# Delta from VectorE dots and a DRAM broadcast, and TensorE transposes in the last group, in a sequence layer on 8 cores

### Which function is being tuned?

```python
xn = _layernorm(x, norm1_w, norm1_b)
gate, gate_gate = jnp.split(xn @ gate_w + gate_b, 2, axis=-1)      # then silu of both
u  = xn * gate @ state_w + state_b
Bm = gate_gate @ state_w + state_b
delta = softplus(jnp.mean(xn @ state_w + state_b, axis=-1, keepdims=True))
y = _selective_scan(jnp.exp(-delta), delta * Bm * u)               # h = dA * h + dBu
x = x + y @ out_w + out_b
x = x + gelu(_layernorm(x) @ mlp_w1 + mlp_b1) @ mlp_w2 + mlp_b2
...
z = _layernorm(x)                                                  # LayerNorm 3
x = x + (silu(z @ w_gate.T / 127) * (z @ w_up.T / 127)) @ w_down.T / 127
```

### What does the change do?

From group 5 on, delta is no longer a TensorE product. Once, in group 3's MLP 2, TensorE turns the column means into rows (`mean_row`) and VectorE writes them back into `WMB`. VectorE then multiplies each group's normalised rows by them and sums over the features, four dots a group; ScalarE and VectorE form delta and its decay for 4 tokens on each partition (`DTOK`, 8 columns), and ScalarE's queue writes them to DRAM and reads them back to all partitions (`DAB`, which holds `DBC` and `ABC`). In the last group, the rows of LayerNorm 3 are transposed by TensorE: the first half before MLP 2's last weight pair, the second half after seven of the eight gate/up pairs of the FFN's first half.

```diff
+    s_delta = nc.dram_tensor("s_delta", [1, 2 * G], F32, kind="Internal").ap()
...
+        DAB = sb("DAB", 2 * G)
+        DBC, ABC = DAB[:, 0:G], DAB[:, G:2 * G]
+        DOTS = [FS[1][:, :].bitcast(BF16), FS[2][:, :].bitcast(BF16)]
...
+            def mean_row():
+                for k in range(KD):
+                    ins = t.matmul(ps[5 + k // 4][:, k % 4 * P:(k % 4 + 1) * P], WMB[:, k * P:(k + 1) * P], IDB[:, :],
+                                   start=True, stop=True)
+                    if k % 4 == 3:
+                        ins.then_inc(p_wm, 1)
...
+            def last_z_transposes(half, banks):
+                for i in range(2):
+                    tau = 2 * half + i
+                    t.wait_ge(a_z, 4 * LAST + tau + 1)
+                    for c in range(KD):
+                        ins = t.transpose(pt[banks[i]][:, c * P:(c + 1) * P],
+                                          HA[:, tau * D + c * P:tau * D + (c + 1) * P], IDB[:, :])
+                    ins.then_inc(p_zT, 1)
...
                         for tp in range(2):
-                            for _ in tm_half("M2", g, h, 8, p_m2, p_m2w, bank_wait, hid_wait, (tp,)):
-                                pass
+                            for jj in tm_half("M2", g, h, 8, p_m2, p_m2w, bank_wait, hid_wait, (tp,)):
+                                if tp == 1 and jj == 6:
+                                    last_z_transposes(0, (0, 1))
...
-                        if 0 < g < NG - 1 and h == 0 and jj == 0:
+                        if 0 < g < NPE - 1 and h == 0 and jj == 0:
                             t.wait_ge(a_g, 16 * (g + 1) + 16)
                             delta(g + 1, XT)
+                            if g == NPE - 2:
+                                mean_row()
...  last_ffn_up
+                    if 14 <= i < 16:
+                        t.wait_ge(a_zT, i - 11)
...
-                    t.wait_ge(d_zl[half], 32)
+                    t.wait_ge(a_zT, 2 * half + 2)
...
+                        if half == 0 and m == 6:
+                            t.wait_ge(a_fg, 24 * LAST + 4)
+                            t.wait_ge(v_h, 24 * LAST + 4)
+                            last_z_transposes(1, (6, 7))
...  ScalarE
+            def token_delta(g):
+                ac.wait_ge(v_p0, g + 1)
+                ac.activation(DLN[:, :], DPRE[:, :], AF.Abs).then_inc(a_dl, 1)
+                ...
+                ac.activation(DTOK[:, NT:2 * NT], DTOK[:, 0:NT], AF.Exp, scale=-1.0).then_inc(a_dl, 1)
+                ac.wait_ge(a_dl, 4 * g + 4)
+                ac.dma_start(out=s_delta.rearrange("o (a p) -> p (o a)", p=P), in_=DTOK[:, :],
+                             allow_slow_non_contiguous=True).then_inc(d_dout, 16)
+                ac.wait_ge(d_dout, 16 * (g - NPE + 1))
+                ac.wait_ge(v_sc, 8 * g)
+                ac.dma_start(out=DAB[:, :], in_=s_delta.broadcast_to([P, 2 * G])).then_inc(d_din, 16)
...
-                    last_ln3_apply()
-                    last_ffn_gate()
+                    last_ln3_apply(0)
+                    evict_last_zT(0, (0, 1))
+                    last_ln3_apply(1)
+                    last_ffn_gate(range(7))
+                    evict_last_zT(1, (6, 7))
+                    last_ffn_gate(range(7, KF + NHALF))
...  VectorE, end of ln1
+                if g >= NPE:
+                    dv.wait_ge(v_h, 24 * (g - 1))
+                    dv.wait_ge(v_wm, 2)
+                    for tau in range(NT):
+                        ...
+                        dv.scalar_tensor_tensor(DOTS[tau % 2], hats[:, tau * D:(tau + 1) * D], 1.0, WMB[:, :], ALU.mult,
+                                                ALU.mult, accum_out=DSUM[:, tau:tau + 1]).then_inc(v_dot, 1)
+                    dv.wait_ge(v_dot, 4 * (g - NPE) + 4)
+                    dv.tensor_scalar(DPRE[:, :], DSUM[:, :], DB[:, 1:2], None, ALU.add).then_inc(v_p0, 1)
...  scan
+                if g >= NPE:
+                    dv.wait_ge(d_din, 16 * (g - NPE + 1))
```

More of the change, by code:

```diff
@@ L144, in build_program @@
         FS = [sb(f"FS{i}", G) for i in range(3)]
-        DBC = sb("DBC", G)
-        ABC = sb("ABC", G)
+        DAB = sb("DAB", 2 * G)
+        DBC, ABC = DAB[:, 0:G], DAB[:, G:2 * G]
+        DOTS = [FS[1][:, :].bitcast(BF16), FS[2][:, :].bitcast(BF16)]
+        DSUM, DPRE, DLN, DTOK = sb("DSUM", NT), sb("DPRE", NT), sb("DLN", NT), sb("DTOK", 2 * NT)
         N1W, N1B = sb("N1W", D), sb("N1B", D)
@@ L174, in sem @@
             return E(nc.semaphore(name))
-        p_xT, p_x2T, p_dl = sem("p_xT"), sem("p_x2T"), sem("p_dl")
+        p_xT, p_x2T, p_dl, p_wm = sem("p_xT"), sem("p_x2T"), sem("p_dl"), sem("p_wm")
+        v_wm, v_dot, d_dout, d_din = sem("v_wm"), sem("v_dot"), sem("d_dout"), sem("d_din")
         p_g, p_s, p_o, p_m1 = sem("p_g"), sem("p_s"), sem("p_o"), sem("p_m1")
@@ L193, in build_program @@
         d_sw = [sem(f"d_sw{i}") for i in range(4)]
-        d_zl = [sem(f"d_zl{i}") for i in range(2)]
+        p_zT, a_zT = sem("p_zT"), sem("a_zT")
         d_yl = [sem(f"d_yl{i}") for i in range(NT + 1)]
@@ L465, in tm_half @@
                     yield jj
+            def last_z_transposes(half, banks):
[6 more added lines that the diff above has]
+                    ins.then_inc(p_zT, 1)
             def mlp2(g):
                 def bank_wait(i):
-                    if 0 < g < NG - 1 and i == 7:
+                    if 0 < g < NPE - 1 and i == 7:
                         t.wait_ge(v_p0, g + 2)
+                    elif g == NPE - 2 and 5 <= i < 7:
+                        t.wait_ge(v_wm, i - 4)
                     elif 0 < g < NG - 1:
@@ L497, in bank_wait @@
                 def bank_wait(i):
-                    if i >= 8:
+                    if 14 <= i < 16:
+                        t.wait_ge(a_zT, i - 11)
+                    elif i >= 8:
                         t.wait_ge((a_fg, v_h)[i % 2], 24 * LAST + (i - 8) // 2 + 1)
-                    else:
+                    elif i >= 2:
                         t.wait_ge(v_m2, 8 * LAST + i + 1)
                 for half in range(2):
-                    t.wait_ge(d_zl[half], 32)
+                    t.wait_ge(a_zT, 2 * half + 2)
                     for m in range(NHALF):
@@ L586, in evict_gate @@
                 for i in groups:
+                    if g >= NPE and i == 8:
+                        ac.wait_ge(v_dot, 4 * (g - NPE + 1))
                     ac.wait_ge(p_g, 16 * g + i + 1)
@@ L607, in decay @@
                 ac.activation(ABC[:, :], DBC[:, :], AF.Exp, scale=-1.0).then_inc(a_dl, 1)
+            def token_delta(g):
+                ac.wait_ge(v_p0, g + 1)
+                ac.activation(DLN[:, :], DPRE[:, :], AF.Abs).then_inc(a_dl, 1)
+                ac.wait_ge(a_dl, 4 * g + 1)
+                ac.activation(DLN[:, :], DLN[:, :], AF.Exp, scale=-1.0).then_inc(a_dl, 1)
+                ac.wait_ge(a_dl, 4 * g + 2)
+                ac.activation(DLN[:, :], DLN[:, :], AF.Ln, bias=1.0).then_inc(a_dl, 1)
+                ac.wait_ge(v_d, g + 1)
+                ac.activation(DTOK[:, NT:2 * NT], DTOK[:, 0:NT], AF.Exp, scale=-1.0).then_inc(a_dl, 1)
[5 more added lines that the diff above has]
+                ac.dma_start(out=DAB[:, :], in_=s_delta.broadcast_to([P, 2 * G])).then_inc(d_din, 16)
             def carry_out(g, cs):
@@ L637, in transpose_z, with last_ln3_apply, evict_last_zT, last_ffn_gate @@
                 ac.dma_start_transpose(BT3[:, :, tau * P:(tau + 1) * P],
[L638 to L651, removed]
+                                       HB[:, tau * D:(tau + 1) * D]).then_inc(d_zT, 16)
+            def last_ln3_apply(half):
+                ac.wait_ge(v_ln3, LAST + half + 1)
+                for tau in (2 * half, 2 * half + 1):
+                    ac.activation(HA[:, tau * D:(tau + 1) * D], X[LAST % 3][:, tau * D:(tau + 1) * D], AF.Identity,
+                                  scale=R3[:, tau:tau + 1], bias=NB3[:, tau:tau + 1]).then_inc(a_z, 1)
+            def evict_last_zT(half, banks):
+                for i in range(2):
+                    tau = 2 * half + i
+                    ac.wait_ge(p_zT, tau + 1)
+                    ac.activation(BT3[:, :, tau * P:(tau + 1) * P],
+                                  pt[banks[i]].rearrange("p (k t) -> p k t", k=KD), AF.Identity).then_inc(a_zT, 1)
+            def last_ffn_gate(qs):
+                for q in qs:
                     ac.wait_ge(p_f, 48 * LAST + 2 * q + 1)
@@ L710, in _ @@
                     evict_gate(g + 1, range(16))
-                    delta(g + 1)
-                    decay(g + 1)
+                    if g + 1 < NPE:
+                        delta(g + 1)
+                        decay(g + 1)
+                    else:
+                        token_delta(g + 1)
                 if g + 1 < NG:
@@ L802, in ln1 @@
                 normalise(g, x, AG1, r[:, 4:8], N1W, N1B, hats, v_xh)
+                if g >= NPE:
+                    dv.wait_ge(v_h, 24 * (g - 1))
+                    dv.wait_ge(v_wm, 2)
```

(24 more changed lines are left out.)

### What does the profiler show before the change?

The page is one execution under the profiler, slowest core; times in us unless marked ns, Lnnn a source line. Parts: engine busy times, 40 slices in busy tenths (PEclk is TensorE's granted clock), DMA queues, the critical chain, the costliest instruction groups (busy, mean ns, idle before and its releaser), DMA issues.

```text
span 4979.6 us, 63580 instructions; the slowest of 8 cores (4972.2 to 4979.6 us)
## 1 busy us (share of the span) xinstructions
PE 4921.1 (99%) x23104; PEld 2250.6 (45%) x23104; DVE 1824.2 (37%) x2928; ACT 1084.1 (22%) x1654; POOL 125.5 (3%) x241
## 2 busy tenths in 40 slices
PE   7999999999999999999999999999999999999989
PEld 3444444444444444444444444444444444444445
DVE  6244341433414335143441524424144342443411
ACT  3222213222122211222112131121311213122121
POOL 0111110000000000000000000000000000000000
PEclk9999999999999999999999999999999999999999
DMA  9989989988764756648566575755757566575563
GB/s 243 177 144 190 167 166 231 182 219 211 199 193 142 198 149 166 190 129 218 141 177 175 144 205 143 183 166 149 202 144 186 159 159 194 144 186 143 161 157 123
DMA packets 374460, 865.69 MB, mean 174 GB/s; under 512 B 184592, under 2 KB 184720, under 8 KB 369936
## 3 DMA queue, kind: packets, MB, share of 16 engines
q1 hardware_dynamic: 179520, 697.48, 46.7%
q0 software_dynamic: 34128, 124.27, 15.6%
q10 hardware_dynamic: 160512, 39.87, 6.6%
HBM read 868.32 MB, written 77.59 MB: 190 GB/s over the span
## 4 chain that ended last, share of the span: by engine, by line
PE 97%; DMA 2%; issue 0%; DVE 0%; ACT 0%; SPq 0%; DVEq 0%; ACTq 0%; POOL 0%; POOLq 0%
PE ps L318 61%; PE ps L459 31%; PE ps L421 4%; DMA X<-x_in 1%; DMA W<-s_G 1%; PE ps L492 1%; DMA BT<-GTGG 0%; PE ps L329 0%; DMA W<-w_G 0%; ACT BT L620 0%; SPq L246 0%; ACT GTGG L645 0%; ACT HID L575 0%; DVE GTGG L811 0%; DVE BN L748 0%
## 5 line engine op out<-in xcount | busy, mean ns | idle before, releaser
L318 PE MATMUL ps<-BT,W 128*128 128x512 bf16 x10112 | 2189.6, 379 | 2.0 <-ACT BT L620 1.5
L459 PE MATMUL ps<-W,HID 128*128 128x512 bf16 x7168 | 1555.2, 379 | 0.0
L318 PEld LDWEIGHTS ps<-BT,W 128*128 128x128 bf16 x10112 | 989.4, 98 | 1195.8 <-issue 5.2
L459 PEld LDWEIGHTS ps<-W,HID 128*128 128x128 bf16 x7168 | 701.2, 98 | 844.7
L940 DVE SCALAR_TENSOR_TENSOR HID<-ps,FS 128x512 bf16<-128x512 f32 x360 | 247.8, 692 | 799.2 <-PE ps L318 756.5
L318 PE MATMUL ps<-GTGG,W 128*128 128x512 bf16 x2048 | 446.9, 380 | 6.7 <-DVE GTGG L811 3.0
L665 ACT ACTIVATE HID<-ps,CBM 128x512 bf16<-128x512 f32 x512 | 343.8, 688 | 494.6 <-PE ps L318 478.8
L318 PE MATMUL ps<-XT,W 128*128 128x512 bf16 x1920 | 419.7, 381 | 1.4 <-ACT XT L575 1.4
L686 ACT ACTIVATE FS<-ps 128x512 f32<-128x512 f32 x360 | 213.1, 597 | 917.5 <-PE ps L318 917.3
L889 DVE TENSOR_TENSOR X<-X,ps 128x512 f32<-128x512 f32 x120 | 77.1, 684 | 664.7 <-PE ps L459 664.7
L318 PEld LDWEIGHTS ps<-GTGG,W 128*128 128x128 bf16 x2048 | 200.4, 98 | 249.7 <-issue 9.7
(11 more groups left out here) (86 smaller groups left out, 1652.9 us busy)
## 6 DMA issues: line engine op xcount, KB each, us to landing
W<-s_M SPq DMA_DIRECT2D x407, 512.0 KB, 4.1
W<-s_F SPq DMA_DIRECT2D x304, 512.0 KB, 3.6
W<-s_FD SPq DMA_DIRECT2D x152, 512.0 KB, 3.9
W<-s_G SPq DMA_DIRECT2D x120, 512.0 KB, 5.6
W<-w_M POOLq DMA_DIRECT2D x105, 512.0 KB, 13.1
W<-w_F POOLq DMA_DIRECT2D x80, 512.0 KB, 6.7
W<-s_S SPq DMA_DIRECT2D x60, 512.0 KB, 4.4
W<-s_O SPq DMA_DIRECT2D x60, 512.0 KB, 4.3
```

Source lines behind the costliest of these rows:

```text
L318: ins = t.matmul(ps[bank][:, :], w[:, c0 + k * P:c0 + (k + 1) * P], rhs[:, k * G:(k + 1) * G], start=(k == 0), stop=(k == KD - 1))
L459: ins = t.matmul(ps[i % 8][:, :], HID[:, k * G + tau * P:k * G + (tau + 1) * P], w[:, 512 * kk:512 * (kk + 1)], start=(k == 0), stop=(k == ...
```

### How fast was the old version?

| | |
|---|---|
| time, median of 3 runs | 4980.67 us (4979.89 to 4983.07) |
| the profiled execution: its own time / span of its slowest core | 4981.14 / 4979.6 us |
| spans of the 8 cores | 4972.2 to 4979.6 us |
| TensorE (PE) busy | 4921.1 us, 99% |
| VectorE (DVE) busy | 1824.2 us, 37% |
| ScalarE (ACT) busy | 1084.1 us, 22% |
| granted TensorE clock, as a share of full speed | 0.998 |
| chain that ended last | PE 97%, DMA 2% |

### What happened to the run time?

Change in run time: -0.33%.

The ratio of after to before is 0.9967, with a 95% interval of 0.9953 to 0.9982. On the 4980.67 us of before that is 16.4 us less (9 to 23 us). That is a time of 4964.2 us. Four runs took 4961.19 to 4968.63 us; runs in which one die had a lower clock are left out of the comparisons here. The profiled execution took 4963.24 us, with spans of 4950.1 to 4961.7 us. The forecast of 4953 us was 11 us too low. Its range ended at 4964 us, just under the measured time, and the interval of the measurement reaches into it.

A forecast was written before the change was run, and what follows sets the result against it. The prediction took TensorE to bound the kernel, busy 4921.1 of 4979.6 us. Its sum was 4980.7 - 19.0 (delta products) + 0.5 (mean row) - 9.5 (last group) = 4952.7; it predicted 4953 us, range 4946 to 4964.

The forecast's parts named there:

- the eleven delta products: Groups 5 to 15: eight delta matmuls a group, 1.73 us on TensorE, go in eleven groups, saving 19.0 us.
- the added mean row: Once, eight 128-column matmuls added on TensorE to make the mean row, costing about 0.5 us.
- The round trip: Delta through DRAM from the head of MLP 2, expected hidden before the scan; landing late would give about 5008 us.
- the rival explanation: Theory B of the experiments: the new DRAM round trip makes other DMA late, and with it TensorE; no chance given.
- the last group's 9.5 us: Last group: TensorE transposes replace the 14.48 us wait, FFN starts 13.4 us earlier; about 9 us stays, 9.5 in the sum.
- later waits: Last group's FFN: some 3.5 us waiting on ScalarE with PSUM banks full, about 2 us for second transposes and evictions.

### Why was the prediction wrong in size and right in direction?

**The main cause of the outcome is the eleven delta products taken from TensorE.** With every DMA transpose replaced by a plain DMA copy, the delta part alone took the kernel from 4976.3 to 4958.5 us; the stretch that holds the products and the added mean row shortened by 18.55 us on each of the eight cores. The forecast had 19.0 - 0.5 = 18.5 us, from eight matmuls in 1.73 us a group. With the DMA transposes in place the same stretch shortened by 17.7 us on core 7 (3978.89 to 3961.17), and by as much in the mean of the cores. This term was right.

**The round trip is hidden, as forecast.** By core, the 4 KB store took 13.9 to 24.8 us and the broadcast 10.1 to 20.4 us (medians), inside MLP 2, and TensorE never waited for them. That it disturbs other DMA, the rival explanation, was not borne out: with the delta part alone and copies no core waited in groups 5 to 14, and a group's four DMA transposes took 20.2 us in the mean before the change and 20.9 after.

**The step that failed is the last group's 9.5 us.** The forecast took the 14.48 us that TensorE of one core stood before the last FFN, let the FFN start 13.4 us earlier, gave 3.5 and about 2 us back to later waits, and put 9.5 us into the sum. Its own terms leave 7.9 us, not 9.5; and it took the wait of the one core that was shown for every core's. As a chain of work it was right: on that core the FFN started 56.4 us after the start of the last MLP 2, where 56.5 had been forecast, TensorE stood 3.70 and 0.82 us more, and the stretch from the last MLP 2 on shortened by 7.7 us (200.6 to 192.9). But the eight cores had waited 7.26 to 14.49 us, 10.8 in the mean, and in the mean the stretch gave 3.7 us. So the new way costs about 7 us of its own, and it only pays where the wait was longer: with plain copies, where the wait was 6.3 to 7.0 us on seven cores and 3.0 on one, it gave nothing (4958.5 us without, 4959.0 with it).

**A smaller part of the miss is that the time is that of the slowest of eight cores, and it changed.** The forecast summed along the core that was slowest before. That core came out at 4952.7 us, 1.5 us of it by luck in the first 800 us. But the slowest is now core 3 with 4961.7 us, 9.0 us more: it stood 6.0 us for late DMA transposes of LayerNorm 2's rows in MLP 1, and lost 1.8 us more while the granted clock, after that stand, was at its lower level of 1.2 GHz. The Trainium skill, in "TensorE: Matmul & The Clock Gate", Part 1, says that the engine's default is the lower clock and activity releases it; this trace agrees, with a mean granted clock of 0.57 in the 8 us around that wait and 1.00 on either side.

Such waits were there before: five over 0.4 us, 11.0 us together, against seven with 13.7 us after. From the gates at 800 us to the last MLP 2, the mean core took 2.1 us longer with transposes than with copies before the change (3980.85 and 3978.74) and 3.0 us longer after (3963.15 and 3960.19). They did not set the end before. The two cores that had most of them, 2 and 6, also had only 8.56 and 9.30 us of wait in the last group, and had reached the gates 4 us earlier than core 7 (795.8 and 796.0 against 800.1); they ended at 4976.8 and 4975.6 us, under the 4979.6 of core 7, which had none of them and waited 14.48 us. After the change the last stretch is 192.5 to 194.2 us on every core, and a late core stays late. In four runs of the changed kernel the slowest core lay 4.9 to 13.0 us above the median one; in nine of the kernel before, 1.2 to 10.5 us (median 3.8); with copies and the whole change, 3.7 to 5.0 us. What held the slowest core is seen in one of those four runs only, the profiled one.

**The sum, then.** The forecast was 28 us. The mean span fell by 21.2 us in the two profiles: 17.4 up to the start of the last MLP 2 and 3.7 from the last group (rounded), against 18.5 and 9.5 in the forecast. The slowest core fell by 17.9 us in them (4979.6 to 4961.7), 3.3 less than the mean. By the ratio over all runs it is 16.4 us.

Two things stay open. Why a late core's last wait was short before was not tested and rests on one profile; cores 3 and 4, which had none of the late transposes, stood as briefly (7.76 and 7.26 us), so it may be chance. And the changed kernel came to 0.9967 with DMA transposes and to 0.9946 with copies, intervals that overlap (0.9953 to 0.9982, 0.9926 to 0.9966); that the late transposes account for just this difference is argued from the waits in the trace, not resolved by the times.

### What carries over to other kernels?

When the time is that of the slowest of several cores, read a wait on every core before it goes into a sum: one core's 14.5 us was 10.8 in the mean. A gain that removes a wait in which cores differ also changes which core is slowest, so ask what the next slowest one waits for. Work taken from a saturated engine is worth its spacing in the timeline (1.73 us for eight matmuls here), not the 379 ns that the page gives as the mean of one. A sum should also be added up again from its own terms: here they gave 7.9 us where 9.5 was entered.

### What did the runs show of the hardware?

Storing 128 x 8 single float32 elements to DRAM, 4 KB in all, took 13.9 to 24.8 us to land (medians of the eight cores of the changed kernel), and the 512 KB broadcast that read them back 10.1 to 20.4 us; on five of the cores the small store took longer, by 6 us or more, and on the other three it did not. The Trainium skill, in "DMA: Bandwidth & Descriptors", section "Anatomy of one DMA — SWDGE (gpsimd) path", gives about 2 us as the fixed part of a DMA's time on that path. This store came from ScalarE's queue, and no run here shows the fixed part by itself; the measured number decides.

Four DMA transposes of a 128 x 1024 bf16 tile each landed 20 us after the first issue in the mean, up to 37 us, beside streaming weights; plain copies of the same tiles in the same 256-byte runs took 12.3 us in the mean and at most 14.1. Yet in the last group the copies kept TensorE waiting 6 to 9 us (one core 3.0) where 0 to 4 had been expected.
